# One program for four stages, attention reordered on every engine, and ScalarE's function sets loaded by hand

### What does this kernel compute?

```python
def attn(x, W_q, W_k, gain, bias, log_mix, log_scale):     # K = 8, head of 32
    sim = einsum('btd,bsd->bts', x, x) / sqrt(D)            # strictly causal
    A = the 8 largest of sim in each row
    q, k = x @ W_q.T, x @ W_k.T
    score = where(A < 0.5, -1e9, q @ k.T / sqrt(32))
    attn = softmax(score - rowmax)
    blended = mix * x + (1 - mix) * (attn @ x)
    return gelu(blended * gain + bias) * scale

def ffn(x, gate_w, w1, w2, w3):                             # 8 experts of 2048
    weights, idx = top_k(softmax(x @ gate_w.T), 2)          # weights normalised
    out_e = (silu(x @ w1[e].T) * (x @ w3[e].T)) @ w2[e].T
    return sum over the 2 chosen experts of weight * out_e

x = x + 0.5 * ffn(layernorm(x))
x = x + attn(layernorm(x))
x = x + 0.5 * ffn(layernorm(x))                             # (8, 2048, 1024) f32
```

### What was edited?

- The four blocks become one, so that no barrier stands between the stages. SyncE's loads of attention's first rows wait for the experts' last reads instead, and their buffers (`x1`) lie elsewhere in the arena. The waits for the stores of y move to GpSimd, ahead of the second experts' indexed weight loads.
- The weight loads that don't depend on the routing take both pieces of w2 (before: one, the other after the gathers) and are cut at 4096 elements. VectorE no longer waits for the stores of normalised rows ahead of the first routing, as those rows lie elsewhere.
- ScalarE's function sets are loaded by named calls: Ln and Exp of the layer norms and the softmax use one set. Gelu has its own.
- Attention's steps have another order on each engine:

| engine | order before | order after |
|---|---|---|
| TensorE | row, qk, sim (s-3), score (s-4), transposes (s-5), message (s-6), row3, gate | message, transposes, score, row, qk, sim, row3, gate |
| ScalarE | rs, row, qk, sim evictions, Exp (s-4), transposes, rs3 (s-7), row3, gate, Gelu (s-6) | rs, rs3, transposes, row, qk, Exp, Gelu, sim evictions, row3, gate |
| VectorE | residual and statistics (s-7), statistics (s), max and penalty (s-3), row max (s-4), norm (s), norm (s-7), message eviction (s-6), gate | statistics (s), residual and statistics (s-7), message eviction, norm (s), row max, norm (s-7), max and penalty, gate |
| GpSimd | pre (s-5), sum (s-6) | sum, pre |

The diff, cut to its core. Changes of indentation alone are left out; of the moved blocks the new places are shown for ScalarE and TensorE.

```diff
+EARLY = 4096
+LN_EXP = "natural_log_exp_and_others"
+SILU = "silu_and_others"
+GELU = "gelu_and_others"
...
+def place13(nth, r, k):
...
+    return (4 * nth + P13 * r + k) % RING13
...
-        self.xn1 = self.xnb[0:2] + [x.bitcast(BF16)[:, 0:D] for x in self.xt[0:14]]
+        self.xn1 = self.xnb[0:2] + [x.bitcast(BF16)[:, half * D:(half + 1) * D]
+                                    for x in self.xt[0:7] for half in range(2)]
 
...
-        self.simb = [vf32(40960 + 8192 * i, T) for i in range(2)]
-        self.pen = [vbf(57344 + 4096 * i, T) for i in range(2)]
-        self.x1 = [vf32((65536 if i < 8 else 155648) + 4096 * i, D) for i in range(NX1)]
+        self.x1 = [vf32((32768 if i < 8 else 155648) + 4096 * i, D) for i in range(NX1)]
+        self.q = vbf(65536, T)
+        self.k = vbf(69632, T)
+        self.simb = [vf32(73728 + 8192 * i, T) for i in range(2)]
+        self.pen = [vbf(90112 + 4096 * i, T) for i in range(2)]
...
-def early13(g, m, k):
-    return g.dma_start(out=m.w13[place13(0, k)], in_=m.d_w13[k * 128:(k + 1) * 128, :])
+def early13(g, m, nth, k):
+    return g.dma_start(out=m.w13[place13(nth, 0, k)], in_=m.d_w13[k * 128:(k + 1) * 128, :],
+                       max_dma_last_dim=EARLY)
...
-    early2(g, m, 1).then_inc(m.s_w2[place2(0, 1)], 16)
...
-            early2(g, m, 0).then_inc(m.s_w2[place2(0, 0)], 16)
+            early13(g, m, 0, k).then_inc(m.s_w13[place13(0, 0, k)], 16)
+        for k in range(P2):
+            early2(g, m, 0, k).then_inc(m.s_w2[place2(0, 0, k)], 16)
...
-            for b in range(10, NT):
-                v.wait_ge(s_row[b], 16)
...
+        a.preload_act_table_set(LN_EXP)
...
+        if nth == 1:
+            for i in range(NX1):
+                g.wait_ge(m.s_out[i], 32 if i < 5 else 16)
...
+        a.preload_act_table_set(SILU)
...
-        for name, a, n in (("row", s - 1, 1), ("qk", s - 2, 1), ("at", s - 5, 2),
+        for name, a, n in (("at", s - 5, 2), ("row", s - 1, 1), ("qk", s - 2, 1),
...
+        sync.wait_ge(m.s_p3, NF * (2 * NR - 2))
+        for b in range(NX1):
+            if slot[b] < 8:
+                sync.dma_start(out=m.x1[slot[b]], in_=m.d_x[of(b), :]).then_inc(s_x[b], 16)
+        sync.wait_ge(m.s_yp, first_tile(2 * NR))
+        sync.wait_ge(m.s_put[2], 16 * (first_tile(2 * NR) // 3))
             for b in range(NX1):
+            if slot[b] >= 8:
                 sync.dma_start(out=m.x1[slot[b]], in_=m.d_x[of(b), :]).then_inc(s_x[b], 16)
...
-            for i in range(NX1):
-                sync.wait_ge(s_out[i], 32 if i < 5 else 16)
...
+            a = s - 6
+            if 0 <= a < NT:
+                g.wait_ge(s_pre, 2 * a + 2)
+                g.wait_ge(s_tb, 2 * a + 2)
+                g.tensor_tensor(m.tb, m.tb, m.pre[a % 2], ALU.add).then_inc(s_sum, 1)
...
-            early2(g, m, 0).then_inc(m.s_w2[place2(0, 0)], 16)
+        for k in range(P2):
+            early2(g, m, 1, k).then_inc(m.s_w2[place2(1, 0, k)], 16)
...
+            if s == 0 or 0 <= s - 7 < NT:
+                c.preload_act_table_set(LN_EXP)
...
+            a = s - 7
+            if 0 <= a < NT:
+                b = ORDER[a]
+                c.wait_ge(s_mv3, a + 1)
+                c.activation(m.rs3[:, b:b + 1], m.mv3[:, 2 * b + 1:2 * b + 2], AF.Ln,
+                             bias=m.eps).then_inc(s_ln3, 1)
+                c.wait_ge(s_ln3, a + 1)
+                c.activation(m.rs3[:, b:b + 1], m.rs3[:, b:b + 1], AF.Exp,
+                             scale=-0.5).then_inc(s_rs3, 1)
+            a = s - 5
+            if 0 <= a < NT:
+                for i in range(ats[a]):
+                    n = turn["at", a, i]
+                    lo, hi = 1024 * i, min(1024 * (i + 1), wide[a])
+                    c.wait_ge(s_tw, n + 1)
+                    if a > 0:
+                        c.wait_ge(s_msg, 2 * a)
+                    c.activation(m.attnT[:, lo:hi], m.psb[n % 2][:, 0:hi - lo],
+                                 AF.Copy).then_inc(s_tev, 1)
...
+                c.wait_ge(s_sum, a + 1)
...
+                    c.wait_ge(s_x2, a)
+                c.preload_act_table_set(GELU)
+                c.activation(m.ge, m.tb, AF.Gelu).then_inc(s_gelu, 1)
+            a = s - 3
...
+                for j in range(sims[a]):
+                    n = sim0[a] + j
+                    lo, hi = 512 * j, min(512 * (j + 1), wide[a])
+                    c.wait_ge(s_sim, n + 1)
+                    if a >= 2:
+                        c.wait_ge(s_pen, a - 1)
+                    c.activation(m.simb[a % 2][:, lo:hi], ps[2 + n % 2][:, 0:hi - lo],
+                                 AF.Copy).then_inc(s_sime, 1)
...
-                a = s - 6
-                if 0 <= a < NT:
-                    c.wait_ge(s_sum, a + 1)
-                    if a > 0:
-                        c.wait_ge(s_x2, a)
-                    c.activation(m.ge, m.tb, AF.Gelu).then_inc(s_gelu, 1)
...
+            a = s - 6
+            if 0 <= a < NT:
+                t.wait_ge(s_tev, turn["at", a, ats[a] - 1] + 1)
+                t.wait_ge(s_sime, sim0[min(a + 3, NT)])
+                if a > 0:
+                    t.wait_ge(s_tb, 2 * a)
+                more = range(1, NT) if ORDER[a] == 0 else range(0)
+                chunks = wide[a] // 128
+                for half in range(2):
+                    for c in range(chunks):
+                        mm = t.matmul(ps[2 + half], m.attnT[:, of(c)],
+                                      m.xn_tm[:, c * D + half * 512:c * D + (half + 1) * 512],
+                                      start=(c == 0), stop=(c == chunks - 1 and not more))
+                    for c in more:
+                        mm = t.matmul(ps[2 + half], m.e0,
+                                      m.xn_tm[:, c * D + half * 512:c * D + (half + 1) * 512],
+                                      start=False, stop=(c == NT - 1))
...
+            a = s - 5
+            if 0 <= a < NT:
+                t.wait_ge(s_exp, a + 1)
+                if ORDER[a] == 0:
+                    t.wait_ge(s_one, 1)
+                for i in range(ats[a]):
...
+            a = s - 4
+            if 0 <= a < NT:
+                b = ORDER[a]
+                t.wait_ge(s_pen, a + 1)
+                t.wait_ge(s_tev, turn["qk", max(ORDER[:a + 1]), 0] + 1)
+                if a > 0:
...
-                        if a >= 4:
-                            t.wait_ge(s_tb, 2 * (a - 3))
+                    if a >= 3:
+                        t.wait_ge(s_tb, 2 * (a - 2))
...
-        first_stage(nc, es, m)
-        ffn(nc, es, m, 0)
-        attention(nc, es, m)
-        ffn(nc, es, m, 1)
+        stages = [first_stage(nc, es, m), ffn(nc, es, m, 0), attention(nc, es, m),
+                  ffn(nc, es, m, 1)]
+        with nc.Block() as block:
+            @block.sync
+            def _(sync):
+                stages[0]["sync"](sync)
+                stages[2]["sync"](sync)
...
+            @block.tensor
+            def _(t):
+                for stage in stages:
+                    stage["tensor"](t)
```

More of the change, by code:

```diff
@@ new lines, in sync_program @@
+    def sync_program(sync):
+        sync.dma_start(out=m.scal[:, 0:1], in_=m.d_lm.broadcast_to((128, 1))).then_inc(s_lm, 16)
+        sync.dma_start(out=m.scal[:, 1:2], in_=m.d_ls.broadcast_to((128, 1))).then_inc(s_ls, 16)
+        for t in range(NT):
+            sync.dma_start(out=m.xt[t],
+                           in_=m.d_x[t * 128:(t + 1) * 128, :]).then_inc(s_x[t], 16)
+        for b in range(NT):
+            sync.wait_ge(s_norm, b + 1)
+            sync.dma_start(out=m.d_xn[b * 128:(b + 1) * 128, :],
+                           in_=m.xn1[b]).then_inc(s_row[b], 16)
@@ new lines, in tensor_program @@
+    def tensor_program(t):
+        t.wait_ge(s_gw, 16)
+        t.wait_ge(m.s_pz, 5)
+        t.wait_ge(s_const, 1)
+        for b in range(NT + 1):
+            if b < NT:
+                t.wait_ge(s_norm, b + 1)
+                if b >= 2:
+                    t.wait_ge(s_tev, b - 1)
+                for c in range(NCH):
+                    mm = t.transpose(m.psb[b % 2][:, c * 128:(c + 1) * 128],
+                                     m.xn1[b][:, c * 128:(c + 1) * 128], m.identb)
+                mm.then_inc(s_tr, 1)
+            if b >= 1:
+                a = b - 1
+                t.wait_ge(s_tev, a + 1)
+                if a >= 2:
+                    t.wait_ge(s_itop, a - 1)
+                for c in range(NCH):
+                    mm = t.matmul(ps[2 + a % 2][:, 0:8],
+                                  m.xnf[a % 2][:, c * 128:(c + 1) * 128],
+                                  m.gwt[:, c * NE:(c + 1) * NE],
+                                  start=(c == 0), stop=(c == NCH - 1))
+                mm.then_inc(s_gate, 1)
+        t.wait_ge(s_const, 6)
+        route_tensor(t, m, r)
@@ new lines, in gpsimd_program, with next13, next2, landed13 @@
+    def gpsimd_program(g):
+        def next13(r, k):
+            piece13(g, m, nth, r, 0, k).then_inc(m.s_w13[place13(nth, r, k)], 16)
```

(196 more changed lines are left out.)

1224 lines of the change are left out of this document (467 added, 757 removed).

### Where does the old version spend its time?

How to read it: one execution, slowest core, us unless ns; L and a number is a source line. 1 busy time by engine, 2 the same in 40 slices (tenths; PEclk the granted TensorE clock), 3 DMA queues, 4 the chain that set the end, 5 groups by cost and what they waited for, 6 DMA issues and landing times. The chain is left out here.

```text
span 2252.3 us, 33134 instructions; the slowest of 8 cores (2213.6 to 2252.3 us)
## 1 busy us (share of the span) xinstructions
PE 1765.7 (78%) x13850; PEld 1267.2 (56%) x13882; DVE 670.2 (30%) x1371; ACT 705.0 (31%) x1132; POOL 590.0 (26%) x510
## 2 busy tenths in 40 slices
PE   2129999899999999444556664189989899999997
PEld 1117776677767777222323332067867667776765
DVE  6252221222212222034554444412212122221222
ACT  8302232222322222054544564022322222232221
POOL 2022222222222311125332233133232223222321
PEclk9999999999999999767777777589999999999999
DMA  9837799997989980491332005959999999999941
GB/s 232 179 56 135 146 176 170 175 173 146 175 167 183 165 155 20 129 203 51 89 75 52 29 33 105 185 108 160 168 157 172 156 172 156 165 171 164 178 71 22
DMA packets 69957, 305.44 MB, mean 136 GB/s; under 512 B 30635, under 2 KB 30635, under 8 KB 57520
## 3 DMA queue, kind: packets, MB, share of 16 engines
q0 software_dynamic: 57712, 268.71, 67.5%
q1 hardware_dynamic: 12096, 34.61, 4.4%
HBM read 915.70 MB, written 67.11 MB: 436 GB/s over the span
## 5 line engine op out<-in xcount | busy, mean ns | idle before, releaser
L913 PE MATMUL ps<-arena 128*128 128x0 bf16 x4096 | 539.6, 275 | 49.6 <-DVE arena L1001 47.3
L920 PE MATMUL ps<-arena 128*128 128x0 bf16 x4096 | 537.5, 275 | 0.0
L948 PE MATMUL psc<-arena 128*128 128x0 bf16 x3072 | 529.6, 334 | 0.0
L1001 DVE TENSOR_TENSOR arena<-ps,arena 128x512 bf16<-128x512 f32 (+1 forms) x512 | 284.2, 557 | 718.9 <-PE ps L920 635.2
L913 PEld LDWEIGHTS ps<-arena 128*128 128x128 bf16 x4096 | 396.1, 99 | 109.5 <-DVE arena L1001 53.9
L920 PEld LDWEIGHTS ps<-arena 128*128 128x128 bf16 x4096 | 403.1, 99 | 51.0
L948 PEld LDWEIGHTS psc<-arena 128*128 128x128 bf16 x3072 | 258.0, 98 | 265.3 <-issue 0.3
L977 ACT ACTIVATE arena<-ps 128x512 bf16<-128x512 f32 (+1 forms) x512 | 249.1, 490 | 505.0 <-PE ps L913 465.7
L986 ACT ACTIVATE arena<-psc,cs 128x512 f32<-128x512 f32 x96 | 66.0, 687 | 544.7 <-PE psc L948 485.9
L227 POOL DMA_INDIRECT arena<-w,idx x128 | 127.1, 993 | 417.2 <-PE ps L920 292.1
L1008 DVE TENSOR_SCALAR arena<-psc,cs 128x512 f32<-128x512 f32 x96 | 72.0, 751 | 507.8 <-PE psc L948 449.8
(11 more groups left out here) (247 smaller groups left out, 1119.9 us busy)
## 6 DMA issues: line engine op xcount, KB each, us to landing
arena<-w POOLq DMA_DIRECT2D x12, 2048.0 KB
arena<-x SPq DMA_DIRECT2D x32, 512.0 KB, 11.0
arena<-yrows POOLq DMA_DIRECT2D x32, 512.0 KB, 7.5
xnrows<-arena SPq DMA_DIRECT2D x32, 256.0 KB, 9.4
y<-arena SPq DMA_DIRECT2D x16, 512.0 KB, 2.6
arena<-w,idx POOLq DMA_INDIRECT x192
arena<-xnrows,gidx POOLq DMA_INDIRECT x96
yrows<-arena,sidx POOLq DMA_INDIRECT x48
```

Of the source, the lines that this page charges most:

```text
L913: mm = t.matmul(pa[:, 0:cap].shape_from_register(shape(r, ab)), w[:, dc * 128:(dc + 1) * 128], x[:, dc * cap:(dc + 1) * cap].shape_from_re ...
L920: mm = t.matmul(pb[:, 0:cap].shape_from_register(shape(r, ab)), w[:, 1024 + dc * 128:1024 + (dc + 1) * 128], x[:, dc * cap:(dc + 1) * cap] ...
L948: mm = t.matmul(ps[4 + 2 * (y % 2) + half].shape_from_register(size), m.h[:, f * 512 + n * 128:f * 512 + (n + 1) * 128], m.w2[place2(r, f ...
L1001: v.tensor_tensor(m.h[:, c * 512:c * 512 + N], ps[2 * (n % 2) + 1][:, 0:N], m.sil[n % 3][:, 0:N], ALU.mult).then_inc(m.s_h, 1)
```

### What were the times without the change?

| what | value |
|---|---|
| median of 3 executions | 2227.02 us (2224.95 to 2239.92) |
| the profiled execution, its own time | 2253.99 us |
| its span, slowest core | 2252.3 us (all cores 2213.6 to 2252.3) |
| TensorE busy, share of the span | 1765.7 us, 78% |
| ScalarE busy | 705.0 us, 31% |
| VectorE busy | 670.2 us, 30% |
| GpSimd busy | 590.0 us, 26% |
| granted TensorE clock, mean of the span | 0.914 to 0.927 over the cores |

### What happened to the run time?

Run time went down by 7.0%.

The changed kernel takes 2074.47 us (median of 4 executions, 2069.26 to 2086.69). In the same session the kernel before took 2227.02 us (2224.95 to 2239.92), and the ratio is 0.9301 with a 95% interval of 0.9253 to 0.9348: 7% faster. Some executions, here one of the kernel before at 2368.18 us, fall into a slow state in which the cores of a die are granted a lower clock; medians and ratios in this text are of the others. In the profiled executions the slowest core went from 2252.3 to 2085.0 us, 167.3 us less.

A forecast was written before the change was run, and what follows sets the result against it. It took attention to be bound by a loop through all engines, with waits at the seams. 75 + 10 + 22 + 20 + 8 = 135 us off 2227 gave 2092 us, between 2045 and 2145 8 times in 10.

The forecast's parts named there:

- the 85 forecast: Attention: 5 us off each of about 15 steps, 75 us, and 10 us for more granted clock.
- the first stage: First routing: its wait of 34.9 us for stored rows goes; weights still have to land, so 22 us counted.
- the gap ahead of attention: Before attention: TensorE idles 49.4 us for rows loaded, then added to twice; early loading counted as 20 us.
- the second routing: Barriers and second routing: some 8 us, which gathers queued behind one more weight piece may take back.
- a loop through all engines: Attention: bound by this loop, not by one engine; the loop left is mostly TensorE's work, about 16 us a step.
- the message's place in the step: Attention: message first lets its eviction, sum and Gelu run under scores and similarities; 19 to 20 us a step estimated.
- 5 us off each of 15 steps: Attention: the new order and fewer table reloads shorten each of about 15 steps by 5 us, 75 us.
- 10 for the clock: Attention: a denser TensorE may also be granted more clock, worth 10 us.
- the step that failed: Attention: from one late step of 24.6 us, 5.02 idle behind the message's eviction, it took 5 us off about 15.
- the loads between Ln and Exp: Attention: Ln and Exp no longer reload tables for each other, 1.28 us a load; counted within the 75 us.
- The seams: Between stages: 20 us ahead of attention from early row loads, some 8 us from barriers and second routing.
- The prediction's rival: Attention: Gelu stalls TensorE some 4 us more a step, early weights eat seams' gain; about 2255 us, slower by over 1%: 0.02.

### Why was the prediction right in its direction and range, and wrong in its parts?

**The total.** 2092 us were predicted, between 2045 and 2145, and 2074.47 were measured: 153 us less than before, where 135 were forecast. Read from the profiles, attention gave 106 us for the 85 forecast, the first stage 38 for 22, the gap ahead of attention 17 for 20, and the second routing 4.5 for 8. These add up to more than 153, as the profiled execution before was 27 us slower than the median of the others. The main cause of the gain is the new order of the engines inside attention. With only that order and the table loads put back, attention took 428.5 us, as before; with the new order alone 330.9; with both 322.6. The order by itself gives 97.6 us of attention's 106 (67.2 if the shared set for Ln and Exp is there first), and the kernel with the order but without the named table loads stood at a ratio of 0.9309 to the kernel before, against 0.9301 for the whole change and 0.9762 without either.

**Attention's loop.** The prediction said that attention is bound by a loop through all engines and that the message's place in the step is what lengthens it. For the late steps that was right, and the chain of waits shows it: in the old order similarities, eviction, maximum, penalty, row maximum, Exp, the weights' evictions and the message's eviction stand in a row. There the forecast of 19 to 20 us a step came true: the late step that it read went from 24.6 to 19.2 us. The term that was too small is 5 us off each of 15 steps, 75 us, plus 10 for the clock, against 106 measured, and the step that failed took that late step as typical. In a middle step, in which a new tile is normalised as well, TensorE waited 5.2 to 7.9 us for the evictions of the similarities and not for the message: ScalarE's evictions stood behind the new tile's norm, whose statistics stood on VectorE behind the residual, which waited for Gelu. The new order moved that aside too, and two middle steps went from 28.0 and 29.5 us to 18.8 and 19.8. Over ten steps it was 8.5 us each, 85 us, and the last steps, behind the last tile's similarities, gave 22 us more (76.0 to 53.7).

**Table loads.** The prediction counted the loads between Ln and Exp as part of what shortens the step. In the old order they do: one set for both took 38.7 us off attention. In the new order 47 more loads, 60 us of ScalarE's time, cost only 8 us; they no longer stand between the weights' evictions and the message's, which would explain it. The two gains overlap by about 30 us.

**The clock.** A denser TensorE would be granted more, the prediction said, worth 10 us. The clock rose: over attention on the slowest core its mean was 0.75 before and 0.84 after, and TensorE was busy for 214 us instead of 248 with the same work (1473 and 1494 matmuls are in the two traces). How much of those 34 us lay on the path was not measured. That the clock is not the main cause is shown: with the named table loads taken out and the new order kept, one core had a mean of 0.75, as before, and took 336.4 us for attention against 428.7. Nor did a busier TensorE always have more clock: with Gelu behind the similarities' evictions one core was busy for 38.1 of 40 us at 0.79, where the changed kernel was busy for 31.3 at 0.96, the same work in both (busy time times clock is 30.1 us).

**The first stage.** 22 us were counted, for VectorE's wait of 34.9 us for stored rows. 38 us came (161.1 to 123.2, medians of the cores). The prediction passed over the cut of the early weight loads at 4096 elements, and the cut alone is enough for nearly all of it: with the wait put back the stage grew by 3 us, to 126.0; with the loads uncut as well it grew to 159.9. With the cut the stores of rows land 25.0 us after issue, without it 62.3. That does not show the wait to be the wrong cause, as the two may stand in for each other: whether taking the wait out gives as much without the cut was not run, and an estimate from the uncut trace says about 28 us. By the Trainium skill (DMA: Bandwidth & Descriptors, section "Queues, rings and completion order") a DMA engine goes round its queues and drains a whole packet of one before it turns to the next. The traces fit that: uncut, the weights' queue moved 708 packets of 14.9 KB in 70 us beside 882 small ones of the stores' queue, and cut, with weights in packets of 2.0 KB, the stores' queue moved 2438.

**The seams.** 20 us were counted ahead of attention, for the rows that are now loaded while the experts still run, and 17 came (49.4 to 32.4); no run takes that load back alone. 8 us were counted for barriers and the second routing; the second routing's median fell by 4.5 us, and on the slowest core by 0.7. There the barrier went and the gathers now wait for the weights ahead of them in the queue, as the prediction had feared: they are issued at 1268.4 us and their rows land at 1306.0.

**The way it could have gone wrong.** The prediction's rival was that Gelu ahead of the evictions stalls TensorE by 4 us a step more than the loop gains. The stall is real, 1.9 to 4.3 us in late steps, and moving Gelu behind the evictions made attention 8 us shorter (314.5 against 322.6). The stall was far too small to turn 106 us around.

### What carries over to other kernels?

In a software pipeline over engines that run in order, write down the loop that one tile closes with the next, and put first in each engine's step what the loop waits for and last what only feeds the next step; here that was worth 98 us (67 with the shared set) with not one operation less. Read a middle step as well as a late one: they can wait for different things. Measure two edits that act on the same loop in a square of four, since their gains need not add: here 98 and 39 us made 106. And where small transfers that something waits for share the DMA engines with large loads that nothing needs yet, cut the large ones: here the small ones then landed in 25 us instead of 62. If a wait for them can be taken out as well, test each edit alone.

### What did the runs show of the hardware that was not expected?

A third level of the granted clock, 0.81, between the full one (2.4 GHz) and the half one (1.2 GHz). In the run without named table loads cores 2, 3, 4 and 5 stood at 0.81 from 1140 to 1160 us, with TensorE busy for 19.1 to 19.3 of those 20 us, while cores 0, 1, 6 and 7 were granted 1.00 and were busy for 16.6 to 17.1. The longer busy time is not more work: busy time times clock is 15.4 to 15.7 us on the first four and 16.6 to 17.1 on the others. Attention took 331.1 to 336.4 us on the four at 0.81 and 326.9 to 330.7 on the others. By the Trainium skill (TensorE: Matmul & The Clock Gate, section "Seeing it yourself") a peak-current limiter takes a whole die to 13/16 of the clock, which is 0.81. The level agrees; that it holds a whole die does not agree, as here two cores of each die had it and the other two hadn't. From 180 to 900 us, in the first experts' stage and the gap behind it, the changed kernel's slowest core ran at a mean of 0.98 with TensorE busy for 681 of 720 us.

A table load took 1283 ns in every group of every run, and the instruction behind it began at once: in the changed kernel the load before Gelu starts at 1150.96 and Gelu at 1152.26, 1.30 us later.
